# The low parts of the tiles move from GpSimd to VectorE, and the order around them changes

## What was changed

GpSimd's loop over the tiles goes. VectorE makes the low part instead, as the last thing in a tile's work: turn of tile t + 2, pieces of the matrix at t, low part of tile t + 2. ScalarE casts tile t + 2 before it copies the result of tile t. Ahead of the loop the first tiles are turned and split in the same manner.

```diff
@@ GpSimd
-            def tile_rest(t, s):
-                pool.wait_ge(tile_high, t + 1)
-                high, low = (u_split[s][:, i, :, :].rearrange("p c b -> p (c b)") for i in range(2))
-                nc.gpsimd.tensor_tensor(low, plain[:, :], high, ALU.subtract).then_inc(tile_low, 1)
-
-            with pool.Fori(0, SURE // BUFS) as pair:
-                for s in range(BUFS):
-                    tile_rest(pair * BUFS + s, s)
...
@@ ScalarE
                     for s in range(BUFS):
                         t = pair * BUFS + s
+                        tile_parts(t + 2, s)
                         copy_result(pair, t, s)
-
-                        tile_parts(t + 2, s)
                         store_result(t, s)
                         load_tile(t + 4, s)
...
-                        copy_result(t // BUFS, t, s)
                         with act.If(act.snap(left // (ON * 3), min_val=0, max_val=1)):
                             tile_parts(t + 2, s)
+                        copy_result(t // BUFS, t, s)
                         store_result(t, s)
@@ VectorE
+            def tile_rest(t, s):
+                dve.wait_ge(tile_high, t + 1)
+                high, low = (u_split[s][:, i, :, :].rearrange("p c b -> p (c b)") for i in range(2))
+                V.tensor_tensor(low, plain[:, :], high, ALU.subtract).then_inc(tile_low, 1)
...
             _, high, low = matrix_piece(1, EARLY - 1, 1, PIECES + EARLY - 1)
+            tile_turn(0, 0, 0)
             high()
-            tile_turn(0, 0, 0)
+            tile_rest(0, 0)
+            tile_turn(0, 1, 1)
             low()
-            tile_turn(0, 1, 1)
+            tile_rest(1, 1)
             matrix_piece(1, EARLY, 1, PIECES + EARLY)[0]()
             with dve.Fori(0, (SURE - CHUNK) // BUFS) as pair:
                 for s in range(BUFS):
                     t = pair * BUFS + s
+                    tile_turn(pair + 1, t + BUFS, s)
                     make_pieces(t, load_step(t))
-                    tile_turn(pair + 1, t + BUFS, s)
+                    tile_rest(t + BUFS, s)
...
-                                make_pieces(t, step)
                                 with dve.If(dve.snap(step // (ON * 3), min_val=0, max_val=1)):
                                     tile_turn(pair + 1, t + BUFS, s)
+                                    make_pieces(t, step)
+                                    tile_rest(t + BUFS, s)
+                                with dve.Else():
+                                    make_pieces(t, step)
```

## What the kernel has to compute

```python
def reference(x, length, adapter_ids, ...params, weight):     # x (128, 64, 1024) f32
    K = _get_kernel(log_dt, C, log_A_real, A_imag, 1024)      # one filter of 1024 taps for each of 64 channels
    y = causal_convolution(x, K) + x * D[:, None]             # by FFT in the reference
    x = x + y * mask(length)                                  # filter stage
    w = weight[adapter_ids]                                   # (16, 1024, 1024) gathered by batch
    return x + jnp.einsum('bsi,boi->bso', x, w)               # adapter stage: x (w^T + 1)
```

## Where the time went without the edit

| | us |
|---|---|
| median of 3 runs | 1329.36 |
| lowest and highest | 1327.49, 1329.81 |
| the profiled execution | 1330.15 |
| its span in the trace | 1328.5 |

### Its profile

The page is one execution under the profiler, slowest core; times in us unless marked ns, Lnnn a source line. Parts: engine busy times, 40 slices in busy tenths (PEclk is TensorE's granted clock), DMA queues, the critical chain, the costliest instruction groups (busy, mean ns, idle before and its releaser), DMA issues.

```text
span 1328.5 us, 22396 instructions
## 1 busy us (share of the span) xinstructions
PE 1205.8 (91%) x6284; PEld 1054.8 (79%) x6285; DVE 985.6 (74%) x612; ACT 292.0 (22%) x288; POOL 346.3 (26%) x167
## 2 busy tenths in 40 slices
PE   0399999999999969899999989999997996999886
PEld 0299999999999967687878868788886885888775
DVE  7675368833665339999969999877879959959970
ACT  1243333333333311111121111211111121111111
POOL 5233333333333312211222221222221121121220
PEclk9999999999999989999999999999998997999898
DMA  7257787889877749766757766665766656656421
GB/s 193 67 180 223 221 282 245 242 284 280 271 250 234 244 127 223 174 167 165 174 149 175 174 172 160 171 166 140 184 147 150 165 136 159 161 148 158 109 72 42
DMA packets 154823, 238.59 MB, mean 180 GB/s; under 512 B 14098, under 2 KB 112530, under 8 KB 154770
## 3 DMA queue, kind: packets, MB, share of 16 engines
q1 hardware_dynamic: 90866, 134.60, 39.4%
q10 hardware_dynamic: 63904, 103.31, 26.5%
HBM read 170.46 MB, written 70.03 MB: 181 GB/s over the span
## 4 chain that ended last, share of the span: by engine, by line
issue 77%; POOL 14%; DVE 4%; PE 3%; DVEq 1%; POOLq 1%; ACT 0%
POOL t_split L367 6%; POOL u_split L374 6%; PE prod_ps L1035 3%; DVE wt L807 2%; DVE wt L803 1%; DVEq L886 0%; DVE turned L798 0%; POOL big L356 0%; DVEq L867 0%; DVE raw L796 0%; POOL big L355 0%; POOL big L360 0%; POOL big L359 0%; POOLq L363 0%; POOLq L376 0%
## 5 line engine op out<-in xcount | busy, mean ns | idle before, releaser
L1035 PE MATMUL prod_ps<-wt,u_split 128*128 x3312 | 771.9, 395 | 57.2 <-DVE wt L807 40.8
L1035 PEld LDWEIGHTS prod_ps<-wt,u_split 128*128 128x128 f32 x3312 | 632.6, 191 | 196.2 <-issue 63.9
L976 PE MATMUL prod_ps<-t_split,u_split 128*128 128x400 f32 (+7 forms) x2304 | 376.1, 320 | 10.9 <-issue 10.4
L976 PEld LDWEIGHTS prod_ps<-t_split,u_split 128*128 128x128 f32 x2304 | 362.8, 190 | 21.0 <-issue 10.7
L374 POOL TENSOR_TENSOR u_split<-plain,u_split 128x1024 fp32r<-128x1024 f32 x69 | 169.6, 2458 | 651.0 <-ACT u_split L484 651.0
L798 DVE STREAM_TRANSPOSE turned<-raw 128x2048 f32<-128x2048 f32 x64 | 262.5, 4102 | 2.2
L807 DVE TENSOR_TENSOR wt<-turned,wt 128x2048 f32 (+1 forms) x64 | 236.4, 3694 | 9.6 <-DVE wt L803 9.2
L367 POOL TENSOR_TENSOR t_split<-strip,t_split 128x1024 fp32r<-128x1024 f32 x64 | 155.7, 2433 | 286.9 <-ACT t_split L427 286.9
L860 DVE STREAM_TRANSPOSE plain<-xn 128x1024 f32<-128x1024 f32 x69 | 145.7, 2111 | 86.8 <-POOL u_split L374 80.6
L491 ACT COPY res<-prod_ps 128x1024 f32<-128x1024 f32 x69 | 70.1, 1017 | 477.9 <-issue 318.1
L772 DVE TENSOR_TENSOR u_split<-turned_ps,u_split 128x1024 fp32r<-128x1024 f32 x64 | 78.0, 1219 | 123.0 <-ACT u_split L433 123.0
(11 more groups left out here) (157 smaller groups left out, 120.0 us busy)
## 6 DMA issues: line engine op xcount, KB each, us to landing
raw<-in_L_cond_weight_dram SPq DMA_DIRECT2D x256, 256.0 KB, 4.7
xn<-x_dram ACTq DMA_DIRECT2D x138, 256.0 KB, 2.8
out_dram<-res ACTq DMA_DIRECT2D x138, 256.0 KB
x_in<-in_x_dram SPq DMA_DIRECT2D x64, 512.0 KB, 4.7
strip<-kpad_dram SPq DMA_DIRECT2D x64, 512.0 KB, 5.9
x_dram<-x_in ACTq DMA_DIRECT2D x64, 512.0 KB, 6.1
kpad_dram<-kmat SPq DMA_DIRECT2D x4, 64.0 KB, 5.0
c_sb<-in_L_cond_C_dram SPq DMA_DIRECT2D x1, 32.0 KB, 2.2
```

The source lines that it names most:

```text
L976: ins = T.matmul(acc[:, lo:hi], u[:, lhs, m, :], t[:, rhs, lo - P * m:hi - P * m], start=(m == 0 and (lhs, rhs) == (0, 0)), stop=(P * m + ...
L1035: ins = T.matmul(prod_ps[:, s, HALF * half:HALF * half + HALF], u_split[s][:, lhs, c, :], wt[:, bass.ds(at_buf + at_w, HALF)], start=(c == ...
```

## Forecast, written ahead of the run

With TensorE almost unbroken in the adapter stage, only the next matrix's readiness and VectorE's run-ahead were taken to count. Gains of 14 us against 13 given back left 1 to 2 us: 1327 us forecast, range 1316 to 1339.

## Timing with the edit

Run time stayed within half a per cent, up by 0.39%.

| | before | after |
|---|---|---|
| median, us | 1329.35 | 1334.33 |
| lowest and highest of 7 runs, us | 1327.49, 1330.4 | 1332.87, 1335.53 |
| span of the profiled execution, us | 1328.5 | 1332.6 |

The changed kernel is slower: ratio 1.0039, 95% interval 1.0027 to 1.0051, about 5 us.

A forecast was written before the change was run, and what follows sets the result against it.

The forecast's parts named there:

- the sum: Adapter stage: 14 us of gains against 13 us given back, near zero, a gain of 1 to 2 us.
- waits at four-tile adapters: TensorE's waits for matrices with four tiles, 17 us together, should fall to about 6.
- waits for the cast: TensorE's waits for the cast of the tile in the adapter stage: most of the 4.0 us goes.
- waits at the short adapters: TensorE's matrix waits grow about 5.5 us at each two-tile adapter, about 2.5 at three tiles; 13 us given back.
- the contention: VectorE's subtraction L807 takes 4.44 us beside GpSimd's low part, 2.29 without; one-piece tile from 12.5 to near 11.6 us.
- The other side: Lockstep leaves VectorE behind by 1 us at each of about 15 changes of matrix: 1340 us; slower 0.32.

## Review

### Why the prediction was wrong

The prediction said 1327 us, a gain of 1 to 2 us that it called near zero, with a chance of 0.42 of faster and 0.32 of slower. The change cost 5 us: 1329.35 to 1334.33, ratio 1.0039 (1.0027 to 1.0051). The time lies within the range of 1316 to 1339, on the other side of no change; that the range held it is no credit to the sum, whose larger errors all went one way.

**The main cause.** The change is a new order and a move of work, and the two pull apart. With the new orders of VectorE (a tile's turn ahead of the pieces) and ScalarE (the cast ahead of the copy), but the low parts left on GpSimd, the kernel took 1319.76 us where the kernel before took 1328.62 beside it: 8.9 us less. The low parts on VectorE cost 14.6 us on top (1334.33 less 1319.76; that run also kept the old opening, the order in which the first tiles are turned and split ahead of the loop, and together the two are worth 1.3 us of wait there) and turn the gain into a loss; beside the changed kernel the old one took 1329.35 us, so the loss is 5.0. At a tile with one piece VectorE's turns start 11.9 us apart with the low part and 10.4 without it, and TensorE needs 10.95 us a tile. So TensorE waits behind adapters of four tiles, 9.2 us together, where the run with the low parts on GpSimd has no listed wait. It is also busy longer: 770.8 us against 760.1. Most of that lies behind short waits, at a lower granted clock: the four stretches behind waits of 2.28 to 3.54 us take 7.7 us more than the same tiles with VectorE's order alone.

**The price of the order: the short adapters.** The pieces of the next adapter's matrix now stand on VectorE behind a tile's turn, which stands behind a low part, which stands behind the end of TensorE's product. At the three adapters of two or three tiles TensorE waits 15.49, 15.46 and 7.66 us where it waited 8.06, 10.80 and 4.02: 15.7 us more. Two runs show that the order makes these waits. With that order alone in the old kernel, and no work added to VectorE, they were 17.9, 17.9 and 11.0 us. With all of VectorE's new work but its pieces free to run ahead, they were 7.4, 7.1 and none. The low part's own length is the smaller share: with it cut to 32 of 1024 columns in the changed kernel the waits were 13.41, 13.75 and 4.67 us.

**The step that failed** is the sum, which put gains of 14 us against a loss of 13. By its terms, in us, with what the traces of the adapter stage show:

| | forecast | measured |
|---|---|---|
| waits at four-tile adapters | -11 | -8.0 |
| waits for the cast | -3 | -4.0 |
| waits at the short adapters | +13 | +15.7 |
| wait at the second tile of the stage | no term | +2.7 |
| TensorE's busy time | no term | -1.1 |
| sum | -1 | +5.3 |

The mechanisms in it, a relief of the subtraction and pieces that start later, are both there; three of its sizes, with the second tile put at nothing, were off by 2.7 to 3.0 us each and all to the same side, and they are taken up below.

**Right: the contention.** The prediction read that the subtraction L807 takes 4.44 us beside GpSimd's 2.39 us and 2.29 us without. After, it took 2.29 us throughout in the adapter stage, and the low part on VectorE 1.20 us, as estimated. A tile with one piece went from 12.5 to 11.9 us, a saving of 0.6 where 0.9 was forecast. The Trainium skill, "SBUF — State Buffer", SBUF: two separate sides, states it as a lock: VectorE and GpSimd share one port pair, and a VectorE operation with two SBUF inputs blocks fully against a GpSimd operation that reads SBUF. By that, the trace agrees: 4.44 less 2.29 is 2.15 us, nearly all of GpSimd's 2.39, which began 0.10 us earlier.

**Overlooked: the order alone removes nearly all of the contention.** The old order set GpSimd's low part beside the subtraction at nearly every tile with a piece. The new order sets it beside the turn of a raw piece, which takes 4.19 us with it and about 4.1 without. With the order alone L807's mean in the adapter stage fell from 3839 to 2437 ns and the four-tile waits from 17.2 to 1.4 us. The prediction credited that gain to the idle GpSimd, and so took the move of the low parts for a saving of 0.9 us a tile. Against the order alone it is an addition: the low part itself is 1.2 us, and the tile grew from 10.4 to 11.9 us.

**Mis-sized: the four-tile adapters.** They were to fall from 17 to about 6 us; they fell to 9.2. The prediction counted 11.6 us for a tile with a piece on VectorE; measured it is 11.7 to 12.2 (turns into `plain` at 568.95, 580.61, 592.49, 604.52 and 616.70 us). And it set TensorE's tile at 11.2 us, the mean over the stage; undisturbed it is 10.95 (43.82 us for four). So VectorE falls behind by about 1 us a tile, where 11.6 against 11.2 says 0.4.

**Mis-sized: the short adapters.** The prediction took one start, 9 us later, less 3 us of work, for both adapters of two tiles. Its own 9 less 3 is 6 us each, where it wrote about 5.5. In us, counted from the end of the last product before the wait:

| | first of two tiles | second of two tiles | three tiles |
|---|---|---|---|
| first piece later by | 8.9 | 5.2 | 5.3 |
| less time from first to last piece | 1.5 | 0.6 | 1.7 |
| wait longer by | 7.4 | 4.7 | 3.6 |
| forecast | 5.5 | 5.5 | 2.5 |

The lead of some 4.4 us over the product of the tile before, which the pieces had in the old kernel, was there at the first of the three only; at the others it was 0.5 to 0.6 us. The work saved is small since at the first adapter only one of the four subtractions had been slowed by GpSimd, and a low part was added. Together the waits grew by 15.7 us for 13.

**Left out: the second tile of the stage.** TensorE's wait there grew from 0.68 to 3.43 us, 2.7 us that the prediction had no term for. The order makes 1.6 us of it: with VectorE's order alone, where one more turn stands ahead of the last piece that the second adapter needs, the wait was 2.27 us. The low parts on VectorE and the new opening make the rest: with them left out it was 2.12 us.

**The other side, as the prediction put it,** was VectorE behind by 1 us at every one of some 15 changes of matrix. It isn't so: 10 tiles pass with no listed wait from 611.10 us, and 20 from 770.30. TensorE waits at eight changes, the second tile of the stage among them, and nearly all of what was added lies at the short adapters and at that second tile.

### What to carry to other kernels

An order on one engine does two things at once: it fixes what that engine must wait for before it may run ahead, and it fixes what runs beside what on the other engines. Price both before moving work between engines, and try the new order alone first: here it removed nearly all of the contention without the move. Where stages have short and long groups, sum the waits by group, as the run-ahead counts at the short ones (two tiles, 20 us of work behind a wait) and the throughput at the long ones.

### What the runs showed of the hardware

- A short wait of TensorE can cost more than itself. Behind 2.28 us of wait the next tile ran at a granted clock of 0.85, and four tiles took 45.45 us instead of 43.82; behind 1.09 us it ran at 1.00. A wait of 2.27 us at the second tile of the stage, in the kernel with VectorE's order alone, cost nothing (1.00, and 43.80 us), so the length of the wait does not settle it. Between the kernels with and without waits of 2 to 6 us at the four-tile adapters TensorE's busy time differs by 9 to 12 us (771.9 and 770.8 against 762.0 and 760.0).
- GpSimd's subtraction slows VectorE's subtraction of two SBUF operands by almost its own length (2.29 to 4.44 us) and its transpose of one hardly at all (4.1 to 4.19 us). With GpSimd's low part nearly gone, and nothing else changed, the kernel takes 1282.58 us, 3.5% less.
